# A gated cross-attention layer on eight cores: one weight piece turned on TensorE instead of two, another order of loads and steps at the start

**Trace summary.** How to read it: one execution, slowest core, us unless ns; L and a number is a source line. 1 busy time by engine, 2 the same in 40 slices (tenths; PEclk the granted TensorE clock), 3 DMA queues, 4 the chain that set the end, 5 groups by cost and what they waited for, 6 DMA issues and landing times.

```text
span 256.4 us, 4335 instructions; the slowest of 8 cores (252.8 to 256.4 us)
## 1 busy us (share of the span) xinstructions
PE 248.7 (97%) x1340; PEld 211.3 (82%) x1340; DVE 175.4 (68%) x479; ACT 128.9 (50%) x269; POOL 189.4 (74%) x185
## 2 busy tenths in 40 slices
PE   7899999999999999999999999999999999999994
...
DVE  3589999998898899685764575491753545553663
ACT  2389999798699545443361353550343312312320
POOL 7257879999999999999799989989467616522320
PEclk9999999999999999999999999999999999999999
DMA  4970456543535238224355434333330000011123
...
DMA packets 14663, 27.51 MB, mean 107 GB/s; under 512 B 6038, under 2 KB 6294, under 8 KB 14640
## 3 DMA queue, kind: packets, MB, share of 16 engines
...
## 4 chain that ended last, share of the span: by engine, by line
PE 73%; POOL 12%; ACT 7%; issue 3%; DMA 2%; DVE 1%; SPq 0%; ACTq 0%
PE gu L1052 13%; PE gu L1050 13%; PE gu L1051 13%; PE down L1074 8%; PE down L1076 7%; PE down L1075 7%; PE tr L969 7%; POOL xn L597 3%; POOL w_in L650 3%; POOL w_in L642 2%; DMA xn<-ctx_kv 2%; PE att L1023 1%; ACT sp L719 1%; ACT codes L671 1%; POOL h L597 1%
## 5 line engine op out<-in xcount | busy, mean ns | idle before, releaser
L1050 PE MATMUL gu<-wgu_hi,xT_hi 128*128 128x512 f32 (+1 forms) x192 | 73.1, 381 | 0.0
L1052 PE MATMUL gu<-wgu_hi,xT_lo 128*128 128x512 f32 (+1 forms) x192 | 71.7, 373 | 0.0
L1051 PE MATMUL gu<-wgu_lo,xT_hi 128*128 128x512 f32 (+1 forms) x192 | 71.3, 371 | 0.0
L1052 PEld LDWEIGHTS gu<-wgu_hi,xT_lo 128*128 128x128 f32 x192 | 36.1, 188 | 6.6
L1050 PEld LDWEIGHTS gu<-wgu_hi,xT_hi 128*128 128x128 f32 x192 | 36.3, 189 | 6.0
L1051 PEld LDWEIGHTS gu<-wgu_lo,xT_hi 128*128 128x128 f32 x192 | 36.2, 189 | 6.0
L597 POOL TENSOR_TENSOR h<-h,scales 128x512 f32<-128x512 f32 (+2 forms) x27 | 24.3, 902 | 22.5 <-DVE scales L800 22.4
L927 DVE TENSOR_TENSOR h<-gu,h 128x256 f32<-128x256 f32 (+1 forms) x48 | 18.3, 389 | 30.4 <-ACT h L769 30.3
L650 POOL TENSOR_TENSOR w_in<-codes,w_spread 128x1024 f32<-128x1024 f16 (+1 forms) x16 | 35.3, 2209 | 3.5 <-DVE codes L432 3.5
L432 DVE TENSOR_SCALAR codes<-codes 128x544 uint16<-128x544 uint16 (+3 forms) x53 | 25.0, 474 | 16.3 <-ACT codes L671 16.0
L597 POOL TENSOR_TENSOR h<-codes,scales 128x512 f32<-128x512 f16 (+2 forms) x27 | 24.0, 888 | 16.4 <-DVE codes L432 16.3
...
## 6 DMA issues: line engine op xcount, KB each, us to landing
...
```

Of the source, the lines that this page charges most:

```text
L1050: pe.matmul(dst, xT_hi[:, t, k, :], hi, start=(k == 0), stop=False)
L1051: pe.matmul(dst, xT_hi[:, t, k, :], lo, start=False, stop=False)
L1052: last = pe.matmul(dst, xT_lo[:, t, k, :], hi, start=False, stop=(k == KD - 1))
```

**Old kernel.**

| what | value |
| --- | --- |
| time, median of 3 runs | 258.27 us (257.22 to 259.36) |
| profiled execution: its time | 258.23 us |
| profiled execution: span of the slowest core | 256.4 us (all cores 252.8 to 256.4) |
| busy: PE, DVE, ACT, POOL | 248.7, 175.4, 128.9, 189.4 us |
| chain that ended last | PE 73%, POOL 12%, ACT 7%, issue 3%, DMA 2%, DVE 1% |

**Reference program.**

```python
x = x + tanh(g_xattn[0]) * xattn(ctx_2048, layernorm(x), mask, b)   # 8 heads, 77 keys
x = x + tanh(g_ffn[0]) * ffn(layernorm(x))

def xattn(memory, query, mask, b):      # no projections
    K, V = split(memory, 2, axis=2)     # split into heads of 64
    logits = (query * 64**-0.5) @ K.T + b[0] - 1e30 * (1 - mask)
    return softmax(logits) @ V

def ffn(x):                             # H, I = 512, 1408
    return fp4_linear(silu(fp4_linear(x, w_gate)) * fp4_linear(x, w_up), w_down)

def fp4_linear(x, w):                   # both quantized in blocks of 16 along the last dim:
    return quant_dequant(x) @ quant_dequant(w).T   # scale = max|block| / 6, nearest FP4 (E2M1) value * scale
```

**Patch.** Only piece 0 is turned on TensorE; piece 1 (gate of group 1) goes the way of the others: it is loaded a second time by rows, its scales go through DRAM, ScalarE rounds it (WC1) and GpSimd makes its low part (WF1). The turns WT2 and WT3 with WH2, WH3, WL2 and WL3 are gone. The keys are loaded right behind the first tile of x instead of behind the second. The mask, the bias and the two gates are loaded as one row each instead of onto 33 or 128 partitions; a small matmul of ones and the gates (GT) spreads the gates over the partitions. The first q is made in two halves of 256 columns, and TensorE turns the first half while the second is made. Tanh and the scaling of the values are steps of their own (TH, VC). All five order tables are new, also in their later parts; the number of W matmuls goes from 56 to 53.

```diff
-TURNED = 2
+TURNED = 1
...
-TURN_TAKEN = ("KT", "QT", "PT", "XT", "HT", "WT")
+TURN_TAKEN = ("KT", "GT", "QT", "PT", "XT", "HT", "WT")
...
 SYNC_STEPS = """
-XD0 XD1 KD0 XD2 XD3 V0 WD0 WD1 XD4 XD5 WA2 WD2 XD6 WB2 WA3 WE2 WD3 WB3 WA4 WE3 WD4 XD7 WA5 WB4 WE4 WA6 WD5 WB5 WE5
...
+XD0 KD0 XD1 XD2 XD3 V0 WD0 WA1 WD1 XD4 WA2 WB1 XD5 WE1 XD6 WA3 WB2 WD2 WE2 XD7 WD3 WB3 WE3 WA4 WD4 WA5 WB4 WA6 WB5
...
 VECTOR_STEPS = """
-LN0 LA0 B0 LN1 LA1 KC0 KC1 LN2 SM0 LA2 LN3 SM1 WS0 LA3 WI0 SM2 SM3 WS1 YR0 WI1 YR1 YM0 YM1 WQ0 LN4 YA0 YA1 SM4 Z0 WS2
-LA4 WI2 LN5 YR2 ZA0 YR3 YM2 SM5 YA2 YM3 LA5 WQ1 LN6 SM6 XS0 YA3 LA6 XI0 WL0 SM7 SM8 WS3 Z1 WI3 YR4 ZA1 YR5 YM4 YM5
...
+LN0 LA0 B0 KC0 LN1 KC1 LA1 LN2 SM0 LA2 SM1 LN3 LA3 WS0 SM2 WI0 WS1 YR0 SM3 YM0 WI1 YR1 YA0 YM1 WQ0 SM4 YA1 SM5 Z0 LN4
+ZA0 LA4 YR2 WS2 LN5 YM2 LA5 SM6 WI2 YR3 WL0 XS0 YA2 XI0 YM3 YR4 WQ1 YA3 YR5 YM4 SM7 WL1 XQ0 Z1 YA4 ZA1 SM8 YM5 WS3
...
 GPSIMD_STEPS = """
-LP0 LP1 LP2 WU0 LP3 WG0 WU1 LP4 XP0 LP5 WG1 LP6 XU0 WU2 XP1 WG2 XG0 XP2 XU1 WU3 XG1 WF2 WG3 XP3 XU2 WF3 LP7 XG2 XU3
-WU4 XP4 XG3 WG4 HU0 XP5 XU4 HG0 WU5 XU5 XG4 HU1 WF4 HG1 XP6 XG5 WG5 HU2 WU6 HG2 WF5 HU3 WG6 HG3 XU6 WU7 XP7 XG6 WF6
...
+LP0 LP1 LP2 LP3 WU0 WG0 XP0 LP4 WU1 LP5 XU0 WG1 XG0 XP1 WU2 WF1 XP2 LP6 XU1 WG2 WU3 XG1 XP3 WG3 WF2 WF3 XU2 LP7 XU3
+XG2 XP4 HU0 XG3 XP5 HG0 WU4 XU4 WU5 HU1 WG4 HG1 XG4 XU5 WF4 XG5 XP6 WG5 HU2 XU6 WF5 HG2 XP7 HU3 WU6 HG3 XG6 XU7 WG6
...
 SCALAR_STEPS = """
-Q0 QC0 Q1 EX0 QC1 EX1 PC0 Q2 PC1 EX2 WR0 PC2 QC2 EX3 Q3 EX4 PC3 QC3 WR1 Q4 PC4 EX5 XN0 WH0 QC4 EX6 Q5 PC5 EX7 WH1 XR0
-PC6 EX8 WR2 PC7 XN1 QC5 PC8 EX9 WH2 WC2 WH3 Q6 EX10 PC9 XR1 PC10 EX11 XH0 WR3 PC11 QC6 XN2 XH1 WC3 SI0 XR2 XN3 SI1
-EX12 EX13 XH2 XR3 PC12 WR4 SI2 XN4 XH3 HR0 Q7 XN5 PC13 SI3 XR4 QC7 SI4 HH0 SI5 WC4 WR5 XR5 HR1 EX14 XH4 EX15 PC14 HH1
...
+Q0 QC0 Q1 TH0 EX0 QC1 Q2 PC0 EX1 VC0 QC2 PC1 EX2 Q3 WR0 PC2 EX3 QC3 EX4 PC3 EX5 PC4 PC5 WH0 XN0 Q4 EX6 WR1 WH1 QC4 Q5
+XR0 EX7 PC6 WC1 PC7 EX8 QC5 EX9 XN1 PC8 WR2 PC9 EX10 XH0 PC10 EX11 Q6 PC11 XR1 QC6 XN2 WR3 WC2 XH1 EX12 XN3 PC12 WC3
+EX13 SI0 SI1 PC13 XR2 Q7 SI2 QC7 XR3 XN4 XH2 HR0 XN5 SI3 XH3 EX14 WR4 EX15 PC14 SI4 HH0 HR1 SI5 XR4 PC15 WR5 WC4 XR5
...
 TENSOR_STEPS = """
-W23 KT0 QT0 W3 SC0 QT1 SC1 PT0 W1 SC2 SC3 PT1 W1 PV0 W2 PV1 PT2 QT2 W6 SC4 PT3 PV2 QT3 SC5 PV3 SC6 PT4 W3 QT4 SC7 WT0
-PV4 W3 PT5 SC8 PT6 W1 WT1 PV5 W7 PT7 PV6 SC9 QT5 PT8 PV7 WT2 SC10 WT3 PV8 SC11 W1 PT9 W3 PT10 XT0 PV9 PV10 PT11 W2
-QT6 PV11 XT1 GU0 GU1 SC12 SC13 GU2 XT2 PT12 GU3 PT13 PV12 XT3 GU4 GU5 QT7 PV13 HT0 SC14 GU6 SC15 XT4 GU7 PT14 HT1 GU8
-XT5 PV14 PT15 DN0 GU9 PV15 HT2 DN1 GU10 DN2 DN3 HT3 GU11 XT6 DN4 DN5 GU12 DN6 XT7 DN7 HT4 GU13 GU14 GU15 HT5 GU16 HT6
...
+W19 KT0 W4 QT0 GT0 W1 SC0 SC1 QT1 PT0 SC2 QT2 SC3 PT1 PV0 PV1 PT2 SC4 QT3 SC5 PV2 PT3 SC6 PT4 PV3 PT5 WT0 PV4 PV5 W3
+QT4 WT1 SC7 W8 SC8 PT6 QT5 W3 PT7 SC9 PV6 PV7 PT8 SC10 PT9 W1 XT0 PV8 SC11 PT10 PV9 PV10 PT11 QT6 W1 PV11 GU0 SC12
+XT1 W6 SC13 PT12 GU1 PT13 PV12 W6 PV13 GU2 QT7 W1 XT2 GU3 XT3 SC14 SC15 GU4 PT14 HT0 GU5 PT15 PV14 GU6 XT4 HT1 PV15
+GU7 DN0 XT5 GU8 GU9 DN1 HT2 GU10 DN2 DN3 XT6 HT3 GU11 DN4 DN5 XT7 GU12 DN6 HT4 DN7 GU13 GU14 GU15 HT5 GU16 DN8 DN9
...
@@ -345,9 +345,9 @@
 
 
         v_in = h[0:KEYS, 0, :]
-        mask_i = h[0:REST + 1, 1, 2 * P:2 * P + KEYS].bitcast(I32)
-        bias = h[0:REST + 1, 1, 0:KEYS]
-        bias_hi = h[0:REST + 1, 1, P:P + KEYS].bitcast(F32R)
+        mask_i = h[0:1, 1, 2 * P:2 * P + KEYS].bitcast(I32)
+        bias = h[0:1, 1, 0:KEYS]
+        bias_hi = h[0:1, 1, P:P + KEYS].bitcast(F32R)
 
         bias_rows = idle_hi[:, 0:HALF_KEYS].rearrange("p (h k) -> p h k", k=KEYS)
         ones = idle_hi[:, D:D + P]
@@ -432,6 +432,10 @@
             engine.tensor_scalar(run_of(bits, m, CODE_ROW), gapped_code(bits, m), ROUNDER, ROUNDER, ALU.add,
                                  ALU.subtract).then_inc(done, 1)
 
+        def q_parts(n):
+
+            return [slice(0, D // 2), slice(D // 2, D)] if n == 0 else [slice(0, D)]
+
         def turn_bank(turn):
             return tr[turn % 2][:, 0, :]
 
@@ -440,6 +444,8 @@
             name, n = TURNS[turn]
             if name == "KT":
                 return kT_made, 2
+            if name == "GT":
+                return tanh_made, 1
             return {"QT": qT_made, "PT": pT_made, "XT": xT_lo_made, "HT": hT_lo_made, "WT": wT_lo_made}[name], n + 1
 
         def w_piece(i):
@@ -680,11 +686,10 @@
                 if kind != "down" and g >= W_SLOTS:
                     act.wait_ge(gu_ps, 2 * cell_of(T // 2 - 1, g - W_SLOTS) + 2)
 
-            act.dma_start(scalars[0:REST + 1, 2:3], xattn_b[None, :].broadcast_to([REST + 1, 1])
-                          ).then_inc(consts_loaded, 16)
-            act.dma_start(mask_i, mask[None, :].broadcast_to([REST + 1, KEYS])).then_inc(consts_loaded, 16)
+            act.dma_start(scalars[0:1, 2:3], xattn_b[None, :]).then_inc(consts_loaded, 16)
+            act.dma_start(mask_i, mask[None, :]).then_inc(consts_loaded, 16)
             for n, src in enumerate((g_xattn, g_ffn)):
-                act.dma_start(scalars[:, n:n + 1], src[None, :].broadcast_to([P, 1])).then_inc(gates_loaded, 16)
+                act.dma_start(scalars[0:1, n:n + 1], src[None, :]).then_inc(gates_loaded, 16)
 
             act.wait_ge(ident_made, 2)
             act.activation(negmax[:, 0:1], ident[:, 0:1], ACT.Exp)
@@ -695,8 +700,9 @@
                     act.wait_ge(ln1_rstd, 3 * n + 3)
                     if n >= Q_BUFS:
                         act.wait_ge(turn_filled, TURN["QT", n - Q_BUFS] + 1)
-                    act.activation(q[:, n % Q_BUFS, :], x1[:, n, :], ACT.Identity, bias=shift[:, m:m + 1], scale=rstd1[:, m:m + 1]
-                                   ).then_inc(q_made, 1)
+                    for cols in q_parts(n):
+                        act.activation(q[:, n % Q_BUFS, cols], x1[:, n, cols], ACT.Identity, bias=shift[:, m:m + 1],
+                                       scale=rstd1[:, m:m + 1]).then_inc(q_made, 2 // len(q_parts(n)))
                 elif stage == "XN":
                     m = n % 2
                     act.wait_ge(ln2_rstd, 3 * n + 3)
@@ -718,16 +724,17 @@
                         keys, top = slice(hd * KEYS, (hd + 1) * KEYS), HALF * (n % 4) + hd
                         act.activation(sp[:, n % SP_BUFS, keys], logits_bank(n)[:, keys], ACT.Exp, bias=negmax[:, top:top + 1]
                                        ).then_inc(exp_made, 1)
+                elif stage == "TH":
+                    act.wait_ge(turn_filled, TURN["GT", 0] + 1)
+                    act.activation(tanhs[:], turn_bank(TURN["GT", 0])[:, 0:2], ACT.Tanh).then_inc(tanh_made, 1)
+                elif stage == "VC":
+                    act.wait_ge(v_loaded, 16)
+                    act.wait_ge(zeroed, 1)
+                    act.wait_ge(tanh_made, 1)
+                    values = v[:].rearrange("p j (h d) -> p (j h) d", d=DH + 1)[:, :, 0:DH]
+                    act.activation(values, v_in.rearrange("p (h d) -> p h d", d=DH), ACT.Copy,
+                                   scale=tanhs[0:KEYS, 0:1]).then_inc(v_scaled, 1)
                 elif stage == "PC":
-                    if n == 0:
-                        act.wait_ge(gates_loaded, 32)
-                        act.activation(tanhs[:], scalars[:, 0:2], ACT.Tanh).then_inc(tanh_made, 1)
-                        act.wait_ge(v_loaded, 16)
-                        act.wait_ge(zeroed, 1)
-                        act.wait_ge(tanh_made, 1)
-                        values = v[:].rearrange("p j (h d) -> p (j h) d", d=DH + 1)[:, :, 0:DH]
-                        act.activation(values, v_in.rearrange("p (h d) -> p h d", d=DH), ACT.Copy,
-                                       scale=tanhs[0:KEYS, 0:1]).then_inc(v_scaled, 1)
                     if n >= SPT_BUFS:
                         act.wait_ge(pv_ps, n - SPT_BUFS + 1)
                     act.wait_ge(turn_filled, TURN["PT", n] + 1)
@@ -811,16 +818,16 @@
                     dve.wait_ge(consts_loaded, 32)
                     dve.tensor_scalar(bias, mask_i, -1.0, 1.0, ALU.mult, ALU.add).then_inc(bias_made, 1)
                     dve.wait_ge(bias_made, 1)
-                    dve.tensor_scalar(bias, bias, MASKED, scalars[0:REST + 1, 2:3], ALU.mult, ALU.add
+                    dve.tensor_scalar(bias, bias, MASKED, scalars[0:1, 2:3], ALU.mult, ALU.add
                                       ).then_inc(bias_made, 1)
                     dve.wait_ge(bias_made, 2)
                     dve.tensor_copy(bias_hi, bias).then_inc(bias_made, 1)
                     dve.wait_ge(bias_made, 3)
                     dve.wait_ge(zeroed, 6)
                     hi = bias_hi.bitcast(F32)
-                    dve.tensor_copy(bias_rows[0:1], of_heads(hi[0:1, :])).then_inc(bias_made, 1)
-                    dve.tensor_tensor(bias_rows[REST:REST + 1], of_heads(bias[REST:REST + 1, :]),
-                                      of_heads(hi[REST:REST + 1, :]), ALU.subtract).then_inc(bias_made, 1)
+                    dve.tensor_copy(bias_rows[0:1], of_heads(hi)).then_inc(bias_made, 1)
```

(65 more changed lines are left out.)

13 lines of the change are left out of this document (9 added, 4 removed).

**Estimate beforehand.** TensorE, almost without gaps from the first gate product, was taken to bound the kernel. Terms: -0.7 start, -1 transposes, -1.5 order, +1.5 GpSimd, stated as about -1.7 us, giving 256.6 us; range 253.5 to 260.0.

**After the run.** Slower: a run takes 1.1% more time than it did.

| what | before | changed |
| --- | --- | --- |
| time, median | 258.21 us | 261.77 us (lowest 259.92) |
| ratio, 95% interval | | 1.0109 (1.0065 to 1.0154) |
| the same two kernels, measured again | 258.15 us | 260.35 us, 1.0077 (1.0054 to 1.0100) |
| profiled execution: time, span of the slowest core | 258.23, 256.4 us | 262.01, 260.2 us |
| spans of all cores | 252.8 to 256.4 us | 253.8 to 260.2 us |

The account below looks back on a forecast made before the run.

Parts of the forecast that it names:

- The time is GU0's start plus the work that is left, and behind 60 us the new order makes no difference: Whole kernel: TensorE runs almost without a gap from the first gate product at 48.23 us; no difference expected behind 60 us.
- First gate product ahead of the second tile's turn, 1.5 to 2 us: TensorE's order: the first gate product, operand ready at 46.1 us, no longer stands behind that turn; 1.5 to 2 us gained.
- Keys earlier and q in halves, 0.7 us: Start: keys land about 1 us earlier and first turns begin with half of q; 0.7 us gained on the path.
- Transposes and low parts gone, 1 us: Piece 1: two VectorE low parts (1.3 us) and eight TensorE transposes go, the transposes worth nearer 1 us.
- GpSimd's 1.3 us more: GpSimd before piece 3's low part: 2.38 us added, 1.06 us removed; 1.3 us more, partly hidden, delaying the third gate product.
- the strongest way to slower: GpSimd critical from 36 to 75 us, its extra 2.4 us passing on, piece 1 late: 260.5 us; slower by over 1%: 0.17.

**Why the prediction was wrong.**

The forecast was 256.6 us, 253.5 to 260.0; the kernel took 261.77 us, 1.0109 (1.0065 to 1.0154) of before, and 1.0077 (1.0054 to 1.0100) when it was measured again.

**The main cause** is the new orders of the engines' steps, behind the first gate product (GU0, the first product of the feed-forward part) and ahead of the ninth (GU8). GU0 did start earlier, by 2.4 us in the median of the cores and by 3.7 us when it was measured again, but the time from there to the end grew as well: from 207.7 to 208.7 us in all cores of before to 211.0 to 211.9 us in the cores of the changed kernel that nothing else disturbed, and to 213.9 to 214.4 us in four cores that also waited in full for a late load. Undisturbed cores thus lose little, 254.5 us in the median against 253.8 before; the time is that of the slowest core, and cores with a short clock fall took 257.5 us against 255.4 before.

The first part is in every core. From GU0 to GU4 a core spends 21.1 to 22.8 us where it was 15.0 to 15.6. About 3.1 us of the 6.1 is work that stood elsewhere (two scores, a turn of q and a values product from behind, the turn of tile 1 from ahead of GU0), 1.4 us are 13 matmuls whose result nobody reads, and the remaining 1.6 us goes in short waits, of which the timelines show 0.5 us or more as idle. That the orders make this, and not the piece that went the other way, is shown by two runs: with two turned pieces in the new orders undisturbed cores take the same 21.1 us, and 210.9 to 211.3 us from GU0 to the end; with one turned piece in the old orders they take 15.0 us, and 207.7 to 208.3. What GU1 and GU2 need, the turn of tile 1 and the low part of piece 3, comes no sooner because GU0 is early: piece 3's low part ended at 54.0 to 58.5 us, against 51.4 to 55.0 before. GpSimd takes tile 1's quantization and piece 1's low part ahead of piece 2's last product in the new order: that product starts at 40.4 to 43.8 us, 33.6 to 36.8 us before. With piece 1's low part moved to VectorE, GpSimd stood 2.37 us waiting for VectorE in its place and the time was 1.0085 (1.0066 to 1.0103). Which of the moved steps delays piece 3 is read from the traces and was not run.

The second part is a wait that only some cores have. SyncE loads the spread scales of piece 4 behind piece 5's scales and its 512 KB of weights, 4.4 us after the scales have landed in the core looked at, and the load then takes 7 to 9 us in the cores that suffer; GpSimd waits for it, and the turn of tile 4 waits for GpSimd. In the profiled executions GU7, the eighth product, came 0.7 to 2.0 us later behind GU6 in five of eight cores, and, measured again, 2.0 us later in two of eight and 0.4 us in a third. Those two were the slow ones of that execution: 257.8 us at clock 1.000 and 258.0 at 0.993, against 253.8 to 254.7 us in five others at 0.999 to 1.000. 2.0 us of that distance is this wait, the rest are short waits ahead of it. That the late load makes such a wait is shown both ways: the kernel before with this order alone lost 5.3 us of TensorE in a core of near full clock, and the changed kernel with the loads put early had no wait of GpSimd for them and at most 0.8 us between GU6 and GU7. How much of the time it is, is not shown: with the loads put early the kernel took 1.0059 (1.0037 to 1.0082) of before, 0.2 to 0.5% less than the changed kernel by the middle values, but the intervals overlap, and the mean over all cores was 255.9 us, against 256.6 and 255.7 us in the two measurements of the changed kernel.

The Trainium skill (DMA: Bandwidth & Descriptors, Two DMAs through the same engine are not ordered) states that within one queue of one DMA engine descriptors start in order. That agrees with the case: the spread load issued behind 512 KB landed after 5.7 to 9.2 us, and the same load, of 512 KB too, after 4.1 to 4.5 us in the kernel before.

Point by point:

- **The time is GU0's start plus the work that is left, and behind 60 us the new order makes no difference.** This is the step that failed. What is left grew by about 3.3 us in undisturbed cores and by 5.6 us in the slowest core of the profiled execution (208.2 to 213.8 us), by the longer stretch up to GU4, at 44 to 66 us, and by the wait for the spread scales, at 66 to 81 us. From GU8 on the step is right.
- **First gate product ahead of the second tile's turn, 1.5 to 2 us.** GU0 came 2.4 us earlier by all parts together, but the gain was taken as if the rest kept its distance. GU0 to GU1 grew from 2.8 us to 6.1 us or more. Putting GU1 ahead of the attention steps didn't help either: 1.0141 (1.0105 to 1.0177), with TensorE waiting for ScalarE and VectorE.
- **Keys earlier and q in halves, 0.7 us.** Worth nothing: alone they gave 0.9997 (0.9974 to 1.0021). The wait for the keys, 0.2 to 1.4 us, became 0.2 to 1.9 us for their copy, at the new matmul for the gates, and one for q.
- **Transposes and low parts gone, 1 us.** Right in kind: with two pieces turned in the new orders, undisturbed cores took 256.1 to 256.6 us, about 2 us more than with one, and the kernel 1.0351 (1.0305 to 1.0397), with clock falls of 17 us in its slowest cores. But it depends on the orders: one turned piece in the old ones took 1.0408 (1.0380 to 1.0437), GU0 being 10 us late.
- **GpSimd's 1.3 us more.** With it counted in full the terms of the prediction give 1.9 to 2.4 us less than before, not the 1.7 us that the forecast has; the difference is small beside the miss. GpSimd's work was also named as the strongest way to slower, with 260.5 us. The size was near, but that is luck: the time from GU0 to GU4 is the same 21.1 us where GpSimd has no low part of piece 1 to make, and the delay came from the orders and from a load that GpSimd waits for.
- **The range.** It was drawn for one mean time. Before, the profiled cores lay within 3.6 us; the change spread them over 6.4 us, and the slowest one counts. The slowest core of the changed kernel's profiled execution also ran its first nine gate matmuls at 0.43 instead of 0.23 us each, 1.8 us, at the lower clock. Clock falls as such are not particular to the change: a third of the cores of before has one too, and 26 to 42% of the changed kernel's.
